# Routing stage of a vision tower on one core: place of the transposes, of their low parts, of the routing bits and of a fetch

## What was changed

The transposes of a group go directly behind the output projection of the next one, in TensorE's order, and their high parts directly behind the copy of oT in ScalarE's order. The low parts go between the sum for the variance and the logits copy in VectorE's order, where GpSimd computes the power. znT gets two buffers. The routing bits of groups 0 to 3 are computed in turn 10, those of groups 4 to 7 behind the last turn; logits gets a second batch for that. The three fetches of the next stage's first parts are issued behind all turns.

```diff
--- before.py
+++ after.py
@@ -1561,13 +1561,13 @@
         rz = mem.sb("rz", [P, TILES])
         z = mem.sb("z", [P, 2, TILES, DIM])
         zn = mem.sb("zn", [P, TILES, DIM])
-        znT = mem.sb("znT", [P, 3, GROUP], F32R)
+        znT = mem.sb("znT", [P, 2, 3, GROUP], F32R)
         eT = mem.sb("eT", [P, GROUP])
         esum = mem.sb("esum", [P, 8])
         emean = mem.sb("emean", [P, 8])
         h1 = mem.sb("h1", [P, GROUP])
         h2 = mem.sb("h2", [RH2 + 1, GROUP])
-        logits = mem.sb("logits", [P, BATCH, TILES, 2 * BITS])
+        logits = mem.sb("logits", [P, 2, BATCH, TILES, 2 * BITS])
         beat = mem.sb("beat", [P, BATCH * TILES, BITS])
         both = mem.sb("both", [P, BATCH * TILES])
         route = mem.sb("route", [P, 2, BATCH * TILES, 8])
@@ -1596,7 +1596,7 @@
         l_mm, l_copied = mem.sem("l_mm"), mem.sem("l_copied")
         route_step, routed = mem.sem("route_step"), mem.sem("routed")
         h4_stored, z_stored = mem.sems("h4_stored", 2), mem.sems("z_stored", 2)
-        zn_stored, bits_stored = mem.sem("zn_stored"), mem.sem("bits_stored")
+        zn_stored, bits_stored = mem.sems("zn_stored", 2), mem.sem("bits_stored")
         RS = 7
 
         def at(i, lag):
@@ -1622,22 +1622,21 @@
                     if g is not None:
                         sp.wait_ge(znt_ready, 2 * (g + 1))
                         for a in range(2):
-                            sp.dma_start(zn_dram[2 * g + a], znT[:, :, span(a, PART)].bitcast(F32)).then_inc(zn_stored, 16)
-                        if g == 2:
-                            sp.wait_ge(zn_stored, 64)
-                            for j in range(XRING):
-                                sp.dma_start(w["part_xs"][:, j, :, :].bitcast(F32), zn_dram[j]).then_inc(w["ffn_x_loaded"][j], 16)
-                    g = at(i, L_LOGITS)
-                    if g is not None and g % BATCH == BATCH - 1:
-                        b = g // BATCH
-                        sp.wait_ge(routed, b + 1)
-                        sp.dma_start(bits_dram[b * BATCH:(b + 1) * BATCH].rearrange("g p t f -> p g t f"),
-                                     route[:, b, :, :].rearrange("p (g t) f -> p g t f", t=TILES)).then_inc(bits_stored, 16)
+                            sp.dma_start(zn_dram[2 * g + a], znT[:, g % 2, :, span(a, PART)].bitcast(F32)).then_inc(zn_stored[g % 2], 16)
+
+                for par in range(2):
+                    sp.wait_ge(zn_stored[par], 32)
+                for j in range(XRING):
+                    sp.dma_start(w["part_xs"][:, j, :, :].bitcast(F32), zn_dram[j]).then_inc(w["ffn_x_loaded"][j], 16)
+                for b in range(2):
+                    sp.wait_ge(routed, b + 1)
+                    sp.dma_start(bits_dram[b * BATCH:(b + 1) * BATCH].rearrange("g p t f -> p g t f"),
+                                 route[:, b, :, :].rearrange("p (g t) f -> p g t f", t=TILES)).then_inc(bits_stored, 16)
 
                 for par in range(2):
                     sp.wait_ge(h4_stored[par], 16 * GROUPS // 2)
                     sp.wait_ge(z_stored[par], 16 * GROUPS // 2)
-                sp.wait_ge(zn_stored, 32 * GROUPS)
+                    sp.wait_ge(zn_stored[par], 16 * GROUPS)
                 sp.wait_ge(bits_stored, 32)
 
             @block.tensor
@@ -1654,6 +1653,14 @@
                             layer(pe, ps_a[t % 2][:, 0:DIM],
                                   [oT[0:HALF, g % 2, 0, span(t, P)], oT[0:HALF + 1, g % 2, 1, span(t, P)]],
                                   [w["cos_proj"][0:HALF, 0, :], w["cos_proj"][0:HALF + 1, 1, :]]).then_inc(projected, 1)
+                    g = at(i, L_TURN)
+                    if g is not None:
+                        pe.wait_ge(zn_ready, g + 1)
+                        wait(pe, znt_ready, 2 * g)
+                        for c in range(2):
+                            for t in range(TILES):
+                                last = pe.transpose(ps_t[c][:, span(t, P)], zn[:, t, feature_cols(c)], w["ident"][:, :])
+                            last.then_inc(turned, 1)
                     g = at(i, L_LOGITS)
                     if g is not None:
                         pe.wait_ge(h2_ready, g + 1)
@@ -1672,20 +1679,12 @@
                     if g is not None:
                         pe.wait_ge(znt_ready, 2 * (g + 1))
                         wait(pe, e_ready, g)
-                        packed_layer(pe, ps_e[:, :], w["r_in_high"], w["r_in_low"], znT, slice(0, RHD)).then_inc(e_mm, 1)
+                        packed_layer(pe, ps_e[:, :], w["r_in_high"], w["r_in_low"], znT[:, g % 2, :, :], slice(0, RHD)).then_inc(e_mm, 1)
                     g = at(i, L_H)
                     if g is not None:
                         pe.wait_ge(h1_ready, g + 1)
                         wait(pe, h2_ready, g)
                         pe.matmul(ps_2[0:RH2, :], w["r_o2"][:, :], h1[:, :], start=True, stop=True).then_inc(h2_mm, 1)
-                    g = at(i, L_TURN)
-                    if g is not None:
-                        pe.wait_ge(zn_ready, g + 1)
-                        wait(pe, znt_ready, 2 * g)
-                        for c in range(2):
-                            for t in range(TILES):
-                                last = pe.transpose(ps_t[c][:, span(t, P)], zn[:, t, feature_cols(c)], w["ident"][:, :])
-                            last.then_inc(turned, 1)
 
             @block.scalar
             def _(act):
@@ -1697,6 +1696,13 @@
                             columns = big[0:HALF, c, :].rearrange("p (n b) -> p b n", b=IMAGES)
                             act.activation(oT[0:HALF, g % 2, c, :].rearrange("p (b n) -> p b n", n=SEQ),
                                            columns[:, 8 * g:8 * (g + 1), :], ACT.Copy).then_inc(o_ready, 1)
+                    g = at(i, L_TURN)
+                    if g is not None:
+                        wait(act, e_mm, g - 1)
+                        wait(act, zn_stored[g % 2], 32 * (g // 2))
+                        for c in range(2):
+                            act.wait_ge(turned, 2 * g + c + 1)
+                            split_high(act, znT[:, g % 2, :, :], ps_t, c).then_inc(zn_high, 1)
                     g = at(i, L_H)
                     if g is not None:
                         act.wait_ge(h1_mm, g + 1)
@@ -1712,13 +1718,6 @@
                         act.wait_ge(h2_mm, g + 1)
                         wait(act, l_mm, g)
                         act.activation(h2[0:RH2, :], ps_2[0:RH2, :], ACT.Gelu, bias=w["r_o2_b"][:, 0:1]).then_inc(h2_ready, 1)
-                    g = at(i, L_TURN)
-                    if g is not None:
-                        wait(act, e_mm, g)
-                        wait(act, zn_stored, 32 * g)
-                        for c in range(2):
-                            act.wait_ge(turned, 2 * g + c + 1)
-                            split_high(act, znT, ps_t, c).then_inc(zn_high, 1)
                     g = at(i, L_MIX)
                     if g is not None:
                         act.wait_ge(z_rooted, g + 1)
@@ -1747,8 +1746,9 @@
                 def route_batch(b):
 
                     n = RS * b
-                    pairs = logits[:, :, :, :].rearrange("p g t (b l) -> p (g t) b l", l=2)
+                    pairs = logits[:, b, :, :, :].rearrange("p g t (b l) -> p (g t) b l", l=2)
                     out = route[:, b, :, :]
+                    wait(dve, routed, b)
                     dve.tensor_tensor(beat[:, :, :], pairs[:, :, :, 1], pairs[:, :, :, 0], ALU.is_gt).then_inc(route_step, 1)
                     dve.wait_ge(route_step, n + 1)
                     dve.tensor_scalar(out[:, :, 0:BITS], beat[:, :, :], w["first_token"][:, 0:1], None, ALU.max).then_inc(route_step, 1)
@@ -1786,14 +1786,16 @@
                             dve.bn_aggr(mv[:, t, :], stats[:, t, :]).then_inc(measured, 1)
                         dve.wait_ge(measured, TILES * (g + 1))
                         dve.tensor_scalar(vare[:, :], mv[:, :, 1], EPS, None, ALU.add).then_inc(varied, 1)
+                    g = at(i, L_TURN)
+                    if g is not None:
+                        for c in range(2):
+                            dve.wait_ge(zn_high, 2 * g + c + 1)
+                            split_low(dve, znT[:, g % 2, :, :], ps_t, c).then_inc(znt_ready, 1)
                     g = at(i, L_LOGITS)
                     if g is not None:
                         dve.wait_ge(l_mm, g + 1)
-                        dve.tensor_copy(logits[:, g % BATCH, :, :],
+                        dve.tensor_copy(logits[:, g // BATCH, g % BATCH, :, :],
                                         ps_l[:, 0:TILES * 2 * BITS].rearrange("p (t l) -> p t l", t=TILES)).then_inc(l_copied, 1)
-                        if g % BATCH == BATCH - 1:
-                            dve.wait_ge(l_copied, g + 1)
-                            route_batch(g // BATCH)
                     g = at(i, L_MIX)
                     if g is not None:
                         dve.wait_ge(rooted, g + 1)
```

(11 more changed lines are left out.)

## The program it belongs to

```python
h = h + o @ out_w.T + out_b                    # o: heads of the cosine attention
z = _ln(h)                                     # input of the third block
e = _gelu(_ln(z, r_ln_g, r_ln_b) @ r_in_w.T + r_in_b)
g = jnp.mean(e[:, RESERVE:, :], axis=1, keepdims=True)
f = jnp.concatenate([e, jnp.broadcast_to(g, e.shape)], axis=-1)
h1 = _gelu(f @ r_o1_w.T + r_o1_b)
h2 = _gelu(h1 @ r_o2_w.T + r_o2_b)
logits = (h2 @ r_o3_w.T + r_o3_b).reshape(B, N, BS, 2)
hard = jax.nn.one_hot(jnp.argmax(logits, axis=-1), 2, dtype=x.dtype)   # the bits; the first token is fixed
...
q = (_ln(z, ln1_g, ln1_b) @ wq.T + bq)         # the next stage, window attention
```

## Baseline

| what | value |
|---|---|
| time, median of 3 | 1194.05 us |
| profiled execution, its own time | 1195.11 us |
| its span | 1193.3 us |
| PE busy | 1093.8 us (92%) |
| DVE busy | 790.0 us (66%) |
| ACT busy | 601.8 us (50%) |
| routing stage, first projection to store of the last bits | 738.34 to about 832 us |
| first matmul of the window attention behind it | 836.06 us |

### Profiler output for the unedited kernel

One profiled execution on the slowest core, in us unless ns is written; L12 is line 12 of the kernel. 1 busy time (PEld: TensorE's weight loads), 2 busy tenths in 40 slices (PEclk: granted clock), 3 DMA queues, 4 the chain that ended last, 5 costly groups with the idle time before them and its releaser, 6 DMA issues. The chain is left out here.

```text
span 1193.3 us, 27605 instructions
## 1 busy us (share of the span) xinstructions
PE 1093.8 (92%) x9820; PEld 893.4 (75%) x9820; DVE 790.0 (66%) x1791; ACT 601.8 (50%) x1129; POOL 479.8 (40%) x653
## 2 busy tenths in 40 slices
PE   6999999699996999967999997787899988999997
PEld 6988987578885888844555554664788877989987
DVE  4667766088885787755899896674488873544542
ACT  0332332188784556533666665663588863232231
POOL 3467556167774122222544443220477770020010
PEclk8999999599999999978999999799699998999999
DMA  9742422123321111101111111573133312222231
GB/s 251 200 132 92 137 87 80 40 61 103 92 85 54 40 53 53 40 27 28 41 27 40 29 32 48 185 238 110 41 97 95 100 55 66 69 77 57 55 81 41
DMA packets 107816, 96.57 MB, mean 81 GB/s; under 512 B 20934, under 2 KB 101385, under 8 KB 106698
## 3 DMA queue, kind: packets, MB, share of 16 engines
q1 hardware_dynamic: 101322, 89.02, 26.3%
q10 hardware_dynamic: 6400, 6.29, 1.5%
HBM read 54.26 MB, written 34.73 MB: 75 GB/s over the span
## 5 line engine op out<-in xcount | busy, mean ns | idle before, releaser
L1232 POOL TENSOR_TENSOR cos_probs<-cos_probs,cos_rtotal 128x384 f32<-128x384 f32 x64 | 53.4, 834 | 79.5 <-DVE cos_rtotal L1272 78.7
L227 PE MATMUL patch_ps_patch<-front_patch_w,patch_raw 128*128 128x192 f32 x384 | 67.5, 335 | 8.8 <-DMA patch_raw<-in_patches 8.8
L227 PEld LDWEIGHTS patch_ps_patch<-front_patch_w,patch_raw 128*128 128x128 f32 x384 | 65.0, 196 | 9.8 <-DMA patch_raw<-in_patches 6.7
L512 POOL TENSOR_TENSOR patch_hT_low<-patch_hT,patch_hT_high 128x512 fp32r<-128x512 f32 x48 | 65.5, 1385 | 14.5 <-DVE patch_hT_high L561 14.3
L227 PE MATMUL last_ps_f<-weights_fc,last_hT 128*128 128x192 f32 x384 | 67.0, 328 | 0.8 <-ACT last_hT L1974 0.8
L227 PEld LDWEIGHTS last_ps_f<-weights_fc,last_hT 128*128 128x128 f32 x384 | 62.2, 190 | 2.6 <-ACT last_hT L1974 1.7
L1974 ACT ACTIVATE last_hT<-last_ps_h,weights_ffn_shift 128x512 f32<-128x512 f32 x48 | 33.1, 690 | 57.7 <-PE last_ps_h L267 57.7
L227 PE MATMUL cos_ps_x<-weights_cos_qkv,weights_part_xT 97*128 97x384 f32 (+1 forms) x128 | 50.6, 544 | 9.0 <-DMA weights_part_xT<-by_token 9.0
L872 POOL TENSOR_TENSOR ffn_probs<-ffn_probs,ffn_rtotal 128x768 f32<-128x768 f32 x32 | 47.1, 1473 | 27.8 <-DVE ffn_rtotal L930 27.6
L872 POOL TENSOR_TENSOR tok_probs<-tok_probs,tok_rtotal 128x768 f32<-128x768 f32 x32 | 47.1, 1473 | 26.6 <-DVE tok_rtotal L930 26.6
L482 ACT ACTIVATE patch_hT<-patch_ps_h,weights_ff_b 128x512 f32<-128x512 f32 x48 | 33.1, 690 | 48.6 <-PE patch_ps_h L267 42.6
(11 more groups left out here) (296 smaller groups left out, 3351.2 us busy)
## 6 DMA issues: line engine op xcount, KB each, us to landing
patch_raw<-in_patches SPq DMA_DIRECT2D x8, 1536.0 KB, 7.8
scratch_y<-patch_yT ACTq DMA_DIRECT2D x16, 384.0 KB, 8.2
weights_part_xs<-scratch_y SPq DMA_DIRECT2D x16, 384.0 KB, 3.6
scratch_zn<-router_znT SPq DMA_DIRECT2D x16, 384.0 KB, 3.4
weights_part_xs<-scratch_zn SPq DMA_DIRECT2D x16, 384.0 KB, 3.5
ffn_res<-scratch_zb SPq DMA_DIRECT2D x16, 200.0 KB, 2.7
scratch_x<-patch_x SPq DMA_DIRECT2D x8, 384.0 KB, 3.0
tok_res<-scratch_x SPq DMA_DIRECT2D x16, 192.0 KB, 2.7
```

The lines of the kernel that those rows point to most:

```text
L227: last = pe.matmul(out, a, b, start=(n == 0), stop=(n == len(lhs) - 1))
L512: pool.tensor_tensor(hT_low[:, k, :], hT[:, k % HRING, :], hT_high[:, k, :].bitcast(F32), ALU.subtract).then_inc(h_low, 1)
L1232: pool.tensor_tensor(probs[:, ring, :, :], probs[:, ring, :, :], rtotal[:, ring % 2, :].unsqueeze(2).to_broadcast([P, HH, SEQ]), ALU.mult) ...
```

## Measured

The edit hardly moved the run time (-0.37%).

The changed kernel took 1192.88 us (median of 12 runs, 1189.75 to 1194.17), the kernel before 1196.84 us (12 runs, 1193.59 to 1200.47): the ratio is 0.9963, with a 95% interval of 0.9949 to 0.9976. By the ratio that is 1196.84 x 0.0037 = 4.4 us faster (2.9 to 6.1 us). A second set of runs of both kernels gave 0.9952 (0.9934 to 0.9970).

A forecast was written before the change was run, and what follows sets the result against it. VectorE's order was taken to bound full turns at 9.54 us, then TensorE at about 8.7; gains of 4.3 (turns 4 to 8), about 1 each (turns 2, 3) and 0.3, less 2.3, net 4.3: 1189.7 us, between 1186.3 and 1193.4.

The forecast's parts named there:

- The sum: Whole routing stage: 6.6 us gained in the turns less 2.3 us lost in turn 9, net 4.3 us.
- A full turn ends at TensorE's own work, 8.7 us: Turns 4 to 8: VectorE falls to about 7.8 us, TensorE bounds at about 8.7; 0.86 us gained each, 4.3 in all.
- the way to a slower kernel: Five full turns: late high parts stall VectorE ahead of the norm, 0.8 us lost each; about 1198.6 us; chance of slower 0.09.
- Early turns give about 1 us each: Turns 2 and 3, which have no H work, should gain about 1 us each.
- The routing bits give 0.3 us: Turn 8: the bits leave it, but about 1.1 of their 1.4 us lay under the power, so 0.3 us gained.
- Turn 9 gives back 2.3 us: Turn 9: transposes wait for ScalarE's normed rows; logits start at about 814.4 instead of 812.10, a loss of 2.3 us.
- otherwise unchanged: Turns 9 to 12: beyond the 2.3 us later start, the chain of matmuls and activations stays as it was.
- The bits and the fetch lie under the drain: Turns 9 to 12: the fetch lies under the chain of matmuls and activations; no cost was counted for it.

## Review

### Why the prediction was right in its difference, and where its terms were off

A turn is measured here from one power (the step of the norm on GpSimd, once a turn) to the next, and the drain from the first H activation of turn 8 to the last second H activation.

The main cause of the gain: the two low parts of the normed rows (1.4 us a turn on VectorE) now run while GpSimd computes the power, instead of at the end of the turn, where the next group's residual additions and TensorE's projection waited behind them. First to eighth power went from 64.92 to 56.32 us. With the low parts alone put back this was 64.41 us and the kernel ran at 1.0025 of before. The main loss: the last group's transposes stand ahead of the logits in turn 9, with no projection to cover them. TensorE waits 2.15 us, and in four of five profiled executions its clock then halves for 3.4 to 6.8 us. With the last group's transposes and split at their old place the drain was 19.29 us instead of 24.75, and the kernel ran at 0.9904 of before instead of 0.9963.

**The sum.** Forecast was 4.3 us faster; the ratio says 4.4 (2.9 to 6.1). The time itself, 1192.88 us, lies 3.2 us above the 1189.7 forecast, since the forecast started from the first 1194.05 us and the kernel before took 1196.84 us over 12 runs. But the near agreement of the difference is in good part luck: the turns gave 2.0 us more than forecast (8.60 against 6.6), the end of the stage gave back 4.1 us more (5.47 + 0.89 against 2.3), and the stage as profiled became only 2.06 us shorter. The next points take the terms one by one.

**A full turn ends at TensorE's own work, 8.7 us.** Right. The power came every 8.69, 8.58 and 8.63 us up to turns 6, 7 and 8, TensorE's projection ran without idle time ahead of it, and both waits of VectorE at the power and at the high part were gone. So the way to a slower kernel, high parts so late that VectorE stands ahead of the norm, did not come about (the forecast put it at 1198.6 us, but its own terms, 1189.7 + 5 x 1.66, give 1198.0). Against 9.92, 9.79 and 9.54 us before, these turns gave 1.23, 1.21 and 0.91 us where 0.86 each was forecast. Of the 1.23 us in turn 6, 0.36 are a wait of VectorE for the load of h, which the kernel before had there behind its fetches and the changed one has not.

**Early turns give about 1 us each.** Wrong for turn 2, too small for the others. The forecast had 1 us each for turns 2 and 3 and 0.86 each for 4 and 5 (it took turn 4 for a full one, though the logits begin in turn 5). From the first to the second power it took 7.70 us before and after: the first low parts of the old order stand behind the second power, so there was nothing to gain ahead of it. The next three turns went from 9.08, 9.53 and 9.36 us to 7.00, 7.99 and 7.73, 5.25 us in all, where the forecast had 2.72. In all, the seven distances between powers gave 8.60 us where the forecast had 6.3. VectorE had waited for the projection in turns 3 and 4, 1.81 and 1.47 us in sum, with TensorE's clock at 0.70 and 0.59 in the 4 us stretches there; after the change these waits were 0.69 and 0.48 us. The forecast took the turns' other waits as fixed; they shrank with the shift. With the low parts alone put back these three turns took 27.84 us against 27.97 before, so it is the shift of the low parts that starts this gain. Which part of it comes through the clock and which through the order was not tried; a second execution of the whole change had 1.40 us of such waits in turn 3 and gained 4.95 us.

**The routing bits give 0.3 us.** Not visible. By time the kernel with both the routing bits and the fetches back in the turns did not differ from the whole change (0.9945 against 0.9963 and 0.9952); the bits were not put back alone.

**Turn 9 gives back 2.3 us.** The forecast said that the last group's transposes would wait for ScalarE's normed rows and hold up the logits. That mechanism was right and its size too: with nine filler matmuls in the wait and the clock at 1.00 the drain was 21.48 us, 2.19 more than with the old order in turn 9. What was left out is what an idle TensorE risks. The granted clock fell from 1.00 to 0.50 behind the wait, and the H chain ran at 1.2 GHz; that added 3.27 us. The drain grew by 5.47 us, not by 2.3, and this is the step that failed: the forecast called the chain behind the wait "otherwise unchanged". Another 0.89 us went at the head of the drain, where the first H activation of turn 8 comes 1.86 us behind the power instead of 0.97, as the transposes now stand ahead of H in that turn. The full turns have the same shift, but there it is no part of the distance between powers; at the end it is, and the sum had no term for it.

The Trainium skill, "TensorE: Matmul & The Clock Gate", section "What's actually happening", says that a gate lets through half or all of the clock's pulses depending on how busy TensorE has been lately. The trace agrees on both levels: E's matmuls start 0.43 us apart in the stretch at 0.50 (810.37 and 810.80 us) and 0.24 us apart at 1.00 (816.82 and 817.06). The same page of the Trainium skill, section "HAM oscillation — how this bites in real kernels", describes a wait for data that leaves the next work at the slow clock; here four executions of five with a wait of 2.15 or 2.16 us did so, and one did not.

**The bits and the fetch lie under the drain.** They do: with the last group alone in its old place the drain took 19.29 us with both in it, against 19.28 before. What the forecast did not see is that fetches in the turns delay the load of h, which matters more once the turns are short: the kernel before waited 0.36 us for h in turn 6. With the fetches alone put back the load for turn 6 was issued behind them, and VectorE waited 2.08 us for it; with fetches and bits put back it waited 2.33 us in the same turn.

What stays open: the profiled stage is only 2.06 us shorter, the times say 4.4. The one profiled execution of before (1195.11 us) is faster than its median of 1196.84, and the stages with unchanged code shift by some us between executions. The profiled execution of the changed kernel is the fastest of its 12. The kernel with the low parts put back shows the same gap: its stage is 5.73 us longer than that of before (103.45 against 97.72), but its time only 3.0 us (0.0025 x 1199.84, the time of before in that set). Both would fit a typical execution of before that is some 2 to 3 us longer than the profiled one; where it loses them was not seen.

### What to carry to other kernels

When work moves ahead in an engine's order, go through the last turn of the pipeline by itself: what covered its wait in a full turn may be missing there, and unlike a full turn the drain has nothing to hide it. A place that is better in turns 2 to 8 can be worse in turn 9; unrolled code can keep the old order there, which was worth 5.87 us of this stage. Count an idle stretch of TensorE as its own length plus the chance of a slow clock behind it.

### What the runs showed of the hardware

- A wait of 2.15 or 2.16 us of a TensorE that had been busy ahead of it was followed by a granted clock of 0.50 in four of five executions, for 3.4 to 6.8 us, and by 1.00 in the fifth. In the one execution with nine 128x128 matmuls in that wait it was 1.00.
- Where three fetches of 384 KB stood ahead of it in SyncE's order, the load of h (384 KB) was issued 2.67 us later for their issuing alone and took 6.9 us to land instead of 5.2; VectorE waited 2.08 us for it in turn 6, where with the fetches behind the turns it did not wait. In the kernel before, with the fetches in turns of over 9 us, it waited 0.36 us.
